# Tokenization and the first LayerNorm merged into one pipelined stage of eight-image groups

## What was changed

`front`, called from inside `logic_attention`, takes the place of `tokenize` and the first `norm_and_turn`. It works on four groups of eight images: input, text and tokens of one group move while another group is embedded and a third is normalized. The embedding writes column tiles of the PE: two 32-column tiles of the main weights for the 6 of 12 steps in which they are not zero, one tile of the x shifts and one of the y shifts for all 12; the weight tensors are cut to match. ACT applies the norms as one scale and offset per image. The later norms work in groups of eight too, with six images of a group on ACT and two on DVE. The constants of the attention are loaded at the end of `front`'s list of DMAs, and the zeroing of the tile `pairs` is dropped.

```diff
...
+def signal(engine, instruction, sem, count):
+    instruction.then_inc(sem, 1)
+    engine.wait_ge(sem, count)
+def after(engine, sem, count):
+    if count > 0:
+        engine.wait_ge(sem, count)
+def ln_tiles(ph, tag, parts):
+    return {n: ph.sb(f"{tag}_{n}", [parts, B, 6] if n == "stats" else [parts, B])
+            for n in ("stats", "sum", "diff", "var", "std", "rstd", "offset")}
+def ln_variance(dve, steps, t, images, var_ready):
+    st = t["stats"][:, images]
+    dve.tensor_tensor(t["sum"][:, images], st[:, :, 1], st[:, :, 4], ALU.add).then_inc(steps.sem, 1)
+    dve.tensor_tensor(t["diff"][:, images], st[:, :, 1], st[:, :, 4], ALU.subtract).then_inc(steps.sem, 1)
+    steps.n += 2
+    steps.done(dve.tensor_tensor(t["var"][:, images], st[:, :, 2], st[:, :, 5], ALU.add))
+    steps.done(dve.scalar_tensor_tensor(t["diff"][:, images], t["diff"][:, images], D / 4.0, t["diff"][:, images], ALU.mult, ALU.mult))
+    dve.tensor_tensor(t["var"][:, images], t["diff"][:, images], t["var"][:, images], ALU.add).then_inc(var_ready, 1)
+def ln_scale(dve, steps, t, images, scale_ready):
+    steps.done(dve.reciprocal(t["rstd"][:, images], t["std"][:, images]))
+    dve.scalar_tensor_tensor(t["offset"][:, images], t["sum"][:, images], -0.5, t["rstd"][:, images], ALU.mult, ALU.mult)\
+       .then_inc(scale_ready, 1)
+def norm_and_turn(nc, name, h, hT, ps, ident, eps, hn=None):
+    M, G, BY_ACT = 8, B // 8, 6
+    BY_DVE = M - BY_ACT
+    with Phase(nc, name) as ph:
+        if hn is None:
+            hn = ph.sb("hn", [N, B, D])
+        t = ln_tiles(ph, "ln", N)
+        names = "stats_done var_ready std_ready scale_ready dve_step by_act by_dve turned moved".split()
+        s = {n: ph.sem(n) for n in names}
+        def images(g):
+            return slice(M * g, M * g + M)
+        with ph.block() as block:
+            @block.vector
+            def _(dve):
+                steps = Steps(dve, s["dve_step"])
+                def statistics(g, which):
+                    for i in which:
+                        dve.bn_stats(t["stats"][:, M * g + i, :], h[:, M * g + i, :]).then_inc(s["stats_done"], 1)
+                def scale(g):
+                    dve.wait_ge(s["std_ready"], g + 1)
+                    ln_scale(dve, steps, t, images(g), s["scale_ready"])
+                    dve.wait_ge(s["scale_ready"], g + 1)
+                    for b in range(M * g + BY_ACT, M * g + M):
+                        dve.tensor_scalar(hn[:, b, :], h[:, b, :], t["rstd"][:, b:b + 1], t["offset"][:, b:b + 1],
+                                          ALU.mult, ALU.add).then_inc(s["by_dve"], 1)
+                for g in range(G):
+                    statistics(g, range(0, 3))
+                    if g:
+                        scale(g - 1)
+                    statistics(g, range(3, M))
+                    dve.wait_ge(s["stats_done"], M * (g + 1))
+                    ln_variance(dve, steps, t, images(g), s["var_ready"])
+                scale(G - 1)
+            @block.tensor
+            def _(pe):
+                for g in range(G):
+                    for i in range(M):
+                        b = M * g + i
+                        if i < BY_ACT:
+                            pe.wait_ge(s["by_act"], BY_ACT * g + i + 1)
+                        else:
+                            pe.wait_ge(s["by_dve"], BY_DVE * g + i - BY_ACT + 1)
+                        tr = pe.transpose(ps[:, b // 4, (b % 4) * N:(b % 4 + 1) * N], hn[:, b, :], ident[0:N, 0:N])
+                        if b % 4 == 3:
+                            tr.then_inc(s["turned"], 1)
+            @block.scalar
+            def _(act):
+                def root(g):
+                    act.wait_ge(s["var_ready"], g + 1)
+                    act.activation(t["std"][:, images(g)], t["var"][:, images(g)], ACT.Sqrt, bias=eps[0:N], scale=1.0 / D)\
+                       .then_inc(s["std_ready"], 1)
+                root(0)
+                for g in range(G):
+                    act.wait_ge(s["scale_ready"], g + 1)
+                    for b in range(M * g, M * g + BY_ACT):
+                        act.activation(hn[:, b, :], h[:, b, :], ACT.Identity, bias=t["offset"][:, b:b + 1],
+                                       scale=t["rstd"][:, b:b + 1]).then_inc(s["by_act"], 1)
+                    if g + 1 < G:
+                        root(g + 1)
+                    for k in range(2 * g, 2 * g + 2):
+                        act.wait_ge(s["turned"], k + 1)
+                        act.activation(hT[:, 4 * k:4 * k + 4, :], ps[:, k, 0:4 * N].rearrange("p (b n) -> p b n", n=N),
+                                       ACT.Copy).then_inc(s["moved"], 1)
+                act.wait_ge(s["moved"], B // 4)
+def front(nc, h, hT, ps, ident, eps, dram, next_loads, w_chain, next_in):
+    CW, M, G, PARTS = 14, 8, B // 8, 4
+    COLS = M * NT
+    with Phase(nc, "front") as ph:
+        sb = ph.sb
+        xv, xh = sb("xv", [128, 3, B * 6, CW]), sb("xh", [128, 3, B, CW, 6])
+        w_main, w_x, w_y = sb("w_main", [128, 2, 3, 64]), sb("w_x", [128, PARTS, 3, 32]), sb("w_y", [128, PARTS, 3, 32])
+        bias, gain, shift = sb("bias", [D, 1]), sb("gain", [NT, D]), sb("shift", [NT, D])
+        tokT, tok = sb("tokT", [D, 2, COLS]), sb("tok", [NT, 2, M, D])
+        hn = sb("hn", [N, 2, M, D])
+        tok_ln, row_ln = ln_tiles(ph, "tok", NT), ln_tiles(ph, "row", N)
+        names = ("weights_in tokens_made tokT_ready tok_turned tok_stats tok_var tok_std tok_scale tok_normed gained h_ready "
+                 "row_stats row_var row_std row_scale row_normed row_turned hT_ready tok_step row_step").split()
+        s = {n: ph.sem(n) for n in names}
+        x_in = [ph.sem(f"x_in{g}") for g in range(G)]
+        txt_in = [ph.sem(f"txt_in{g}") for g in range(G)]
+        def images(g):
+            return slice(M * g, M * g + M)
         with ph.block() as block:
             @block.sync
             def _(sp):
...
+                sp.dma_start(w_x[:], dram["tok_w_x"]).then_inc(s["weights_in"], 16)
+                for g in range(G):
+                    rows = slice(6 * M * g, 6 * M * (g + 1))
+                    sp.dma_start(xv[:, :, rows, :], dram["x_v"][:, :, rows, :]).then_inc(x_in[g], 16)
+                    if g == 0:
+                        sp.dma_start(w_y[:], dram["tok_w_y"]).then_inc(s["weights_in"], 16)
+                        sp.dma_start(w_main[:], dram["tok_w_main"]).then_inc(s["weights_in"], 16)
+                    sp.dma_start(xh[:, :, images(g)], dram["x_h"][:, :, images(g)]).then_inc(x_in[g], 16)
+                    if g == 0:
+                        sp.dma_start(bias[:], dram["tok_bias"]).then_inc(s["weights_in"], 16)
+                        sp.dma_start(gain[:], dram["tok_gain"].partition_broadcast(NT)).then_inc(s["weights_in"], 16)
+                        sp.dma_start(shift[:], dram["tok_shift"].partition_broadcast(NT)).then_inc(s["weights_in"], 16)
+                    sp.dma_start(h[NT:N, images(g), :], dram["txt"][images(g)].rearrange("b t d -> t b d")).then_inc(txt_in[g], 16)
+                for tile, name in next_loads:
+                    sp.dma_start(tile[:], dram[name]).then_inc(next_in, 16)
+                sp.dma_start(w_chain[:], dram["la_chain"].partition_broadcast(N)).then_inc(next_in, 16)
             @block.tensor
             def _(pe):
...
+                def embed(g, steps):
+                    for i in steps:
+                        p, c = (1, 2, 0, 3)[i // 3], i % 3
+                        rows = slice(6 * M * g, 6 * M * (g + 1))
+                        x_v = xv[:, c, rows, p:p + 11:2]
+                        x_h = xh[:, c, images(g), p:p + 11:2, :]
+                        first, last = i == 0, i == 11
+                        if i < 6:
+                            for j in range(2):
+                                pe.matmul(ps[32 * j:32 * j + 32, g % 2, 0:COLS], w_main[:, p - 1, c, 32 * j:32 * j + 32], x_v,
+                                          start=first, stop=i == 5)
+                        pe.matmul(ps[64:96, g % 2, 0:COLS], w_x[:, p, c, :], x_v, start=first, stop=last)
+                        mm = pe.matmul(ps[96:128, g % 2, 0:COLS], w_y[:, p, c, :], x_h, start=first, stop=last)
+                    if last:
+                        mm.then_inc(s["tokens_made"], 1)
+                def turn_tokens(g):
+                    pe.wait_ge(s["tokT_ready"], g + 1)
+                    after(pe, s["tok_normed"], M * (g - 1))
+                    for i in range(M):
+                        tr = pe.transpose(ps[0:NT, 2 + 2 * (g % 2) + i // 4, i % 4 * D:(i % 4 + 1) * D],
+                                          tokT[:, g % 2, i * NT:(i + 1) * NT], ident[:])
+                    tr.then_inc(s["tok_turned"], 1)
+                def turn_rows(g):
+                    for half in range(2):
+                        after(pe, s["hT_ready"], 2 * (g - 1) + half + 1)
+                        for i in range(4 * half, 4 * half + 4):
```

(159 more changed lines are left out.)

## What the kernel has to compute

```python
# tokens: five projections of 16x16 patches of x (3 channels, 96x96), shifted by half a patch
main = proj(x, W_main, b_main)                       # 64 outputs
xl, xr = proj(_shift2d(x, 0, -8), W_sx, b_sx), proj(_shift2d(x, 0, 8), W_sx, b_sx)   # 16 + 16
yu, yd = proj(_shift2d(x, -8, 0), W_sy, b_sy), proj(_shift2d(x, 8, 0), W_sy, b_sy)   # 16 + 16
tok = jnp.concatenate([main, xl, xr, yu, yd], axis=-1)        # 32 x 36 x 128
tok = (tok - mu) * jax.lax.rsqrt(var + EPS) * ln_g + ln_b     # h: tokens, then 77 text rows
h = jnp.concatenate([tok, txt], axis=1)                       # 32 x 113 x 128
h = h + attention_0(layernorm(h))     # two softmax maps, a small convolution over maps, gates
h = h + expert_choice(layernorm(h))
h = h + attention_1(layernorm(h))
h = h + lstm_experts(layernorm(h))
```

## Where the time went without the edit

| What | Value |
|---|---|
| Median of three runs | 2627.47 us (2611.75 to 2633.1) |
| Profiled execution | 2611.67 us, span 2609.9 us, granted clock 0.922 |
| Busy share of the span | PE 84%, DVE 72%, ACT 62%, POOL 22% |
| PE busy, 40 slices of 65 us, in tenths | 5348999999999999999954958778569999999998 |
| DVE busy, same slices | 0543888888888888888655445673668788888886 |
| Granted PE clock, same slices | 9658999999999999999865979999769999999999 |

### Its profile

One profiled execution on the slowest core, in us unless ns is written; L12 is line 12 of the kernel. 1 busy time (PEld: TensorE's weight loads), 2 busy tenths in 40 slices (PEclk: granted clock), 3 DMA queues, 4 the chain that ended last, 5 costly groups with the idle time before them and its releaser, 6 DMA issues. The chain is left out here.

```text
span 2609.9 us, 55965 instructions
## 1 busy us (share of the span) xinstructions
PE 2198.0 (84%) x22566; PEld 1555.1 (60%) x22566; DVE 1868.2 (72%) x2584; ACT 1619.1 (62%) x2458; POOL 570.5 (22%) x263
## 2 busy tenths in 40 slices
PE   5348999999999999999954958778569999999998
PEld 2135444454444444454323746664459999999998
DVE  0543888888888888888655445673668788888886
ACT  0025888888888888888751314332157777777776
POOL 0023444444444444444210001331000000000000
PEclk9658999999999999999865979999769999999999
DMA  4017777777777777777611000000122222212220
GB/s 172 0 45 199 210 204 213 220 208 218 216 205 206 211 215 217 209 219 216 166 41 41 1 8 3 1 1 21 66 72 77 74 69 69 69 69 74 71 69 34
DMA packets 110228, 306.64 MB, mean 117 GB/s; under 512 B 20334, under 2 KB 56936, under 8 KB 109209
## 3 DMA queue, kind: packets, MB, share of 16 engines
q1 hardware_dynamic: 109977, 303.11, 39.7%
HBM read 170.09 MB, written 80.65 MB: 96 GB/s over the span
## 5 line engine op out<-in xcount | busy, mean ns | idle before, releaser
L579 ACT ACTIVATE la_hid<-ps,la_b 128x904 f32<-128x904 f32 (+1 forms) x480 | 450.8, 988 | 72.6 <-PE ps L434 71.7
L1515 PE MATMUL ps<-ls_xm,ls_w_in_parts 128*128 128x226 f16 x3072 | 467.7, 261 | 13.2 <-DVE ls_xm L1596 9.0
L1523 PE MATMUL ps<-ls_state_parts,ls_w_rec_parts 128*128 128x226 f16 x2976 | 448.0, 259 | 0.0
L1542 ACT ACTIVATE ls_gates<-ps,ls_bias 128x226 f32<-128x226 f32 x768 | 301.6, 446 | 127.0 <-PE ps L1523 126.9
L434 PE MATMUL ps<-la_pairs,la_w 32*64 32x452 f32 x3584 | 311.0, 573 | 45.3 <-ACT la_hid L579 42.4
L1515 PEld LDWEIGHTS ps<-ls_xm,ls_w_in_parts 128*128 128x128 f16 x3072 | 294.5, 97 | 23.1 <-issue 9.3
L1523 PEld LDWEIGHTS ps<-ls_state_parts,ls_w_rec_parts 128*128 128x128 f16 x2976 | 285.2, 96 | 6.3
L447 PE MATMUL ps<-la_hid,la_w 128*32 128x452 f32 x1856 | 248.3, 560 | 1.0 <-ACT la_opened L585 1.0
L408 POOL TENSOR_TENSOR la_P<-la_S,la_top 113x904 f32<-113x904 f32 x64 | 153.3, 2395 | 263.9 <-DVE la_top L682 263.9
L434 PEld LDWEIGHTS ps<-la_pairs,la_w 32*64 32x64 f32 x3584 | 74.3, 131 | 186.4 <-issue 113.0
L396 POOL TENSOR_TENSOR la_P<-la_P,la_inv 113x904 f32<-113x904 f32 x64 | 132.1, 2085 | 189.7 <-DVE la_inv L661 189.7
(11 more groups left out here) (294 smaller groups left out, 4247.8 us busy)
## 6 DMA issues: line engine op xcount, KB each, us to landing
la_pairs<-la_maps SPq DMA_DIRECT2D x224, 452.0 KB, 6.1
la_gate<-la_opened SPq DMA_DIRECT2D x448, 113.0 KB, 3.4
ls_w_all<-ls_weights SPq DMA_DIRECT2D x32, 904.0 KB, 4.1
la_maps<-la_ST SPq DMA_DIRECT2D x32, 791.0 KB
la_maps<-la_S SPq DMA_DIRECT2D x32, 791.0 KB
ls_m_all<-ls_masks SPq DMA_DIRECT2D x32, 456.0 KB, 3.6
la_maps<-la_Cr SPq DMA_DIRECT2D x32, 395.5 KB
la_maps<-la_Cl SPq DMA_DIRECT2D x32, 395.5 KB
```

Source lines behind the costliest of these rows:

```text
L579: act.activation(hid[:, u % 4, 0:n], ps[:, bank:bank + n, 0:HALF], ACT.Gelu_apprx_tanh, bias=b1[:])\
L1515: mm = pe.matmul(out_j, w_in_parts[:, w, e, j, :], xm[:, t % 2, e, :, x, 0:N], start=((w, x) == PASSES[0]), stop=(t == 0 and (w, x) == PAS ...
L1523: mm = pe.matmul(out_j, w_rec_parts[:, w, e, j, :], state_parts[:, x, e], start=False, stop=((w, x) == PASSES[-1]))
L1542: return act.activation(dst, ps[:, n % 3 * 2 + j // 2, j % 2 * 256:j % 2 * 256 + C], ACT.Tanh if j == 3 else ACT.Sigmoid, bias=bias[:, e, ...
```

## Measured

Faster: a run takes 4.3% less time than it did.

The changed kernel took 2507.11 us, the median of four runs (2502.71 to 2518.84), beside 2625.44 before (now four runs, 2611.75 to 2633.1). The ratio is 0.9566, with a 95% interval of 0.9519 to 0.9612: 4.3% faster. The two profiled executions differ a little less, by 107.9 us of span (2609.9 to 2502.0), because the profiled run of before was one of its shorter ones.

A forecast was written before the change was run, and what follows sets the result against it. The prediction held that no engine bounds the kernel where the change acts, as the work is in series. Savings of 72 (front end), 7 (attention's opening) and 17 (later norms) make 96, giving 2530 us, range 2508 to 2550.

The forecast's parts named there:

- the front end saves 72 us, as serial engines overlap: Ahead of the attention: PE and DVE, idle in turn before, overlap in the new stage, ending at about 83 us; 72 saved.
- 20, 3 x 16 and 15 us: New front stage: 20 us to fill, 3 x 16 round the loop, a 15 us tail; about 83 us.
- 8 us for a group's embedding on narrow tiles: PE's embedding in the new front stage: narrow tiles overlap, so one group takes an estimated 8 us.
- three later norms save 5 to 6 us each, 17 in all: Later norms, about 28 us each before: grouped, 22 to 23, with DVE about 5 per group and ACT less; 17 saved.
- 16 in about 4.5 us: DVE's work per group in the new front stage: 16 statistics, priced at about 4.5 us.
- the attention's opening saves 7 us: Attention's start: the 6.7 us wait for the last constant goes, the 6.1 us zeroing vanishes beside it; 7 saved.
- table reloads, tiles that do not overlap, a lower clock: Strongest way to end slower: ACT's table switches cost 52 us, embedding some 70, clock perhaps 40; about 2660 us, chance 0.02.

## Review

### Why the prediction came close in its time and was partly wrong in its reasons

**The main cause.** The profiled span fell by 107.9 us, and the largest part, 44.7 us, is one that the diff only brings along: LayerNorm statistics written out instruction by instruction in place of a hardware loop on DVE. With that alone in the old kernel the time fell from 2623.7 to 2580.3 us; the front end (all that runs ahead of the attention) shrank by 18.4 us and each of the three later norms from 26.3 to 17.0. The parts, one on top of the other:

| Part | How it was found | us |
|---|---|---|
| Statistics written out, in the front end | old kernel with this alone: barrier ahead of the attention 155.2 to 136.8 | 18.4 |
| The three later norms | 26.3 to 17.5 each; written-out statistics alone give 17.0 | 26.3 |
| Embedding on column tiles | added to written-out statistics: barrier 136.8 to 112.2 | 24.6 |
| PE starts at 14.8, not 29.0 | holding it 24.1 us, until all input is in, moves the barrier by 23.5 | 14.2 |
| Overlap of the groups, and work taken off DVE | what is left, from PE's start to the barrier: 83.2 to 67.0 | 16.2 |
| Attention's constants loaded early | barrier to first matmul: 9.4 to 2.4 | 7.0 |
| Stages that were not touched | sum of both traces' differences | 1.2 |

In this order written-out statistics are 44.7 of 107.9 us, tiles 24.6, and what was meant as the heart of the change 30.4: the early start, the overlap and ACT in DVE's place. The order matters. With the loop put back around the later norms' statistics and all else kept as changed, the three norms took 18.8 us more (71.4 for 52.6), not the 27.9 by which writing them out alone had shortened them; the loop in the new front end was not tried.

**Step: the front end saves 72 us, as serial engines overlap.** It saved 73.4, but only 16.2 of it is left for the overlap of the groups, and that part also holds less work on DVE: 30.1 us busy up to the barrier, where the old stages with tiles and written-out statistics had 47.5. The sum came out because it counted the whole new stage from its end, fill plus loop plus tail. It so contained the tiles and the early start, which it named without a share of their own, and the statistics, which it did not name. Its pieces were 20, 3 x 16 and 15 us. The starts of DVE's token statistics give the measured ones:

```profile
26.95 1.68 DVE L330 BATCH_NORM_STATS2 front_tok_stats<-ps 36x6 f32<-36x128 f32 x8 [26.08 <-PE ps L246]
...
35.47 1.67 DVE L330 BATCH_NORM_STATS2 front_tok_stats<-ps 36x6 f32<-36x128 f32 x8
...
51.02 1.67 DVE L330 BATCH_NORM_STATS2 front_tok_stats<-ps 36x6 f32<-36x128 f32 x8 [6.65 <-PE ps L246]
...
64.27 1.68 DVE L330 BATCH_NORM_STATS2 front_tok_stats<-ps 36x6 f32<-36x128 f32 x8 [4.34 <-PE ps L246]
```

The fill took 27.0 us, the three turns of the loop 8.5, 15.6 and 13.3 (37.3 in all), and the tail to the barrier 17.5. The fill was 7 too low and the tail 2.5, the loop 10.7 too high, and the errors nearly cancelled: the total came out right by luck.

The loop itself, transposes of rows that wait for ACT and token statistics that wait for transposes behind them on PE, is in the trace. Waits of the changed kernel, 23 to 82 us (the 37.1 include the fill of 26.1, so 11.0 are waits round the loop):

```profile
DVE front_tok_stats L330 <- PE ps L246: 37.1, 3, 26.1
...
ACT front_tok_std L281 <- DVE front_tok_var L98: 16.4, 4, 5.9
PE ps L255 <- ACT front_hn L297: 16.4, 4, 8.5
```

PE is full while it embeds the first three groups, busy for 24.86 of the 25 us from 15 to 40. Behind that no engine is: from 40.8 us to the barrier at 81.8, PE is busy for 23.4 us, ACT for 25.4 and DVE for 20.2, and each waits for another in turn.

**Step: 8 us for a group's embedding on narrow tiles.** Right: the first took 9.1 us, the second 8.3 with 1.0 of transposes in it. The first group's first nine passes on a tile came 0.48 us apart and its later ones 0.30, although the profile has the granted clock at 1.00 there. From PE's start to DVE's first tokens the old stage went from 53.6 to 30.8 us with tiles, 1.74 times. An estimate of the most that this layout could give is 2: each of the twelve steps puts two full-width matmuls side by side, on four tiles in six steps and on two in the others. The trace stays under it. The Trainium skill, "TensorEngine Tiling (Array Packing)", section "Theoretical Speedup", allows up to 4 times where the small dimension is 32 or less; with 1.74 the trace is within that too. Full-width matmuls inside the new stage cost 22 us (2529.0 for 2507.1), so the loop did not hide PE.

**Step: three later norms save 5 to 6 us each, 17 in all.** This term was mis-sized. Each saved 8.7 to 8.8, 26.3 in all, which is 9 of the 23 us by which the prediction of 2530 lay above the 2507.11 measured (a microsecond under the range's low end of 2508). Some 10 more are scatter between runs: the medians lie 118.3 us apart, the profiled pair 107.9. The cause was mistaken too. The prediction priced statistics at the duration that the old ones show (16 in about 4.5 us, 0.28 each), left out the gap between them, and let groups and ACT make the gain. But written-out statistics start every 0.19 us (32 of them from 1353.3 to 1359.3), and looped ones every 0.49. It gave a group about 5 us. With the loop put back in the grouped norms the groups did follow each other every 4.7 to 4.9 us, and the norms took 23.7 to 24.0 us; written out, the groups came every 3.6 us and the norms took 17.5. With the loop gone and no groups the norms took 17.0.

By the trace, grouping has no gain left because the limit moved from DVE to ACT; no run varied ACT's share to show it. In the ungrouped norm with written-out statistics DVE is busy for 16.3 of 17.0 us and ACT for 5.4; in the grouped one DVE for 12.7 of 17.5 and ACT for 14.9. Windows of the expert choice's norm after (length; busy us of PE, PEld, DVE, ACT, POOL; granted clock; DMA share; GB/s):

```profile
1295.00:1300.00 5.00, 3.43 (x10) 1.74 (x10) 4.60 (x26) 4.70 (x14) 0.00 (x0) 0.50 0.00 0
1300.00:1305.00 5.00, 3.98 (x12) 1.93 (x11) 1.34 (x7) 4.70 (x14) 0.00 (x0) 0.50 0.00 0
```

ACT is busy for 4.70 of each 5 us, in the second of them with DVE nearly done.

**Step: the attention's opening saves 7 us.** Right, 9.4 to 2.4, and for the reason given, that the wait for the last constant goes. With the constants and the zeroing put back at the attention's head, its first matmul again came 9.4 us behind the barrier, and ACT and DVE waited for the last of the constants, not for the zeroing.

**The way it could have ended slower: table reloads, tiles that do not overlap, a lower clock.** ACT did not reload its table at each switch: one load of 1.28 us precedes the first bias add, one the first square root, and square roots, scaling and copies then run without another. The tiles did overlap. The granted clock did fall, to 0.51 (the 1.2 GHz level) at 45 to 50 us, to 0.52 at 60 to 65 and to 0.50 from then on; PE had been busy for 1.94 us of 40 to 45 and 2.03 of 55 to 60. The last group's first six passes on a tile came 0.48 us apart, the later ones 0.30, so the clock cost that embedding about 1 us. What it cost the transposes behind is not known.

### What to carry to other kernels

Before crediting a pipeline, read the pitch of the small instructions, from start to start, and not their duration. Here the statistics in a hardware loop had 0.20 us of idle time each that ended on "issue", and writing out the loop removed it with no new stage at all. A large restructuring brings such side changes along, so add them to the old kernel one at a time, on top of each other, and take one of them out of the new kernel as well, since its worth depends on the order. Spreading work over another engine pays only while the first is the bottleneck; here the norm's limit seems to have moved from DVE to ACT, for no gain.

### What was not expected of the hardware

- A DVE instruction in the hardware loop costs its pitch, not its length: 0.49 us from start to start for a bn_stats of 0.29, and 0.19 written out (32 of them in 6.29 us), where each lasts 0.28 and so overlaps the next. That is 0.30 us more an iteration. The Trainium skill, "Advanced Engine Details and Errata", section "Control Flow Timing", has a compare-and-branch at about 108 ns and a plain branch at about 51. No run here times a branch by itself, and the two together are less than the 0.30 measured. What the rest of it is stays open.
- The same scaling of 113x128 elements starts every 0.26 us on DVE (8.29 us for 32) and every 0.39 on ACT (3.18 us for 8).
- The split input loads finished later: the last tile of x landed at 38.9 us with grouped loads (in the run that held PE for it), where PE had all input and weights at 30.1 before. In the changed kernel PE waits for no load behind its start at 14.8, since it asks for a quarter at a time.
